# Splitting the row maxima into two bf16 parts on GpSimd instead of VectorE

**Trace summary.** One profiled execution on the slowest core, in us unless ns is written; L12 is line 12 of the kernel. 1 busy time (PEld: TensorE's weight loads), 2 busy tenths in 40 slices (PEclk: granted clock), 3 DMA queues, 4 the chain that ended last, 5 costly groups with the idle time before them and its releaser, 6 DMA issues.

```text
span 224.3 us, 4454 instructions
## 1 busy us (share of the span) xinstructions
PE 163.9 (73%) x1313; PEld 92.5 (41%) x1316; DVE 191.9 (86%) x402; ACT 125.9 (56%) x260; POOL 120.5 (54%) x160
## 2 busy tenths in 40 slices
PE   0516042596999989989989988968988597849941
PEld 0403021264565545545555553533454242315620
DVE  2899999988679989989989989987989567998982
ACT  0324110126878877876877877744658557927901
POOL 8098369645424576575576486678447955030001
PEclk9985555667999999999999999996999679988985
DMA  4599698330533533523534533543000000000025
GB/s 123 139 225 321 230 168 299 70 73 16 153 73 76 168 76 84 158 73 71 165 73 83 159 71 82 154 89 54 4 3 7 0 0 0 3 0 0 0 47 140
DMA packets 33353, 20.94 MB, mean 93 GB/s; under 512 B 3700, under 2 KB 32372, under 8 KB 33332
## 3 DMA queue, kind: packets, MB, share of 16 engines
q1 hardware_dynamic: 31064, 16.90, 32.7%
q0 software_dynamic: 864, 3.28, 4.1%
q10 hardware_dynamic: 1408, 0.56, 1.0%
HBM read 13.13 MB, written 7.34 MB: 91 GB/s over the span
## 4 chain that ended last, share of the span: by engine, by line
DVE 39%; PE 35%; issue 18%; POOL 3%; DMA 1%; DVEq 0%; SPq 0%; POOLq 0%; ACT 0%
DVE max_cols L833 11%; PE pv_ps L992 10%; PE max_ps L960 10%; PE exp_ps L978 7%; DVE w_pow L822 3%; DVE xn L804 2%; PE misc_a L1008 2%; DVE w_pow L819 2%; DVE o_t L766 2%; DVE norm L297 1%; DMA x_sb<-in_x 1%; DVE norm L305 1%; DVE max_parts L749 1%; DVE max_parts L743 1%; DVE xn_sb L716 1%
## 5 line engine op out<-in xcount | busy, mean ns | idle before, releaser
L637 ACT ACTIVATE probs<-exp_ps 128x512 f32<-128x512 f32 x120 | 69.4, 597 | 38.7 <-PE exp_ps L978 37.4
L833 DVE TENSOR_REDUCE max_cols<-max_ps 128x2 f32<-128x512 f32 x120 | 78.9, 676 | 12.6 <-PE max_ps L960 12.0
L960 PE MATMUL max_ps<-k_exp,q_exp 128*128 128x256 bf16 x240 | 49.0, 289 | 25.7 <-DVE max_cols L833 12.7
L978 PE MATMUL exp_ps<-q_exp,k_exp 128*128 128x256 bf16 x240 | 46.7, 280 | 0.4 <-DVE max_cols L833 0.4
L960 PEld LDWEIGHTS max_ps<-k_exp,q_exp 128*128 128x128 bf16 x240 | 17.3, 100 | 54.6 <-DVE max_cols L833 29.9
L992 PE MATMUL pv_ps<-probs,v_ext 128*32 128x256 f32 x512 | 36.2, 403 | 0.1
L978 PEld LDWEIGHTS exp_ps<-q_exp,k_exp 128*128 128x128 bf16 x240 | 23.5, 100 | 6.2 <-issue 2.5
L992 PEld LDWEIGHTS pv_ps<-probs,v_ext 128*32 128x32 f32 x512 | 13.8, 113 | 14.0 <-issue 5.8
L437 POOL TENSOR_TENSOR w_sum<-w_stage,w_pow 128x1024 f32<-128x1024 f32 x6 | 16.0, 2687 | 1.1 <-DVE w_pow L822 1.1
L454 POOL TENSOR_TENSOR parts<-left,parts 128x512 bf16<-128x512 f32 x8 | 9.5, 1188 | 13.0 <-ACT parts L610 13.0
L944 PE MATMUL misc_b<-xn_sb,w_proj 128*128 128x256 f32 (+1 forms) x16 | 7.0, 528 | 12.7 <-DVE xn_sb L716 12.7
(11 more groups left out here) (116 smaller groups left out, 325.0 us busy)
## 6 DMA issues: line engine op xcount, KB each, us to landing
parts_dram<-parts SPq DMA_DIRECT2D x16, 192.0 KB, 2.3
q_exp<-parts_dram SPq DMA_DIRECT2D x16, 192.0 KB
k_exp<-parts_dram SPq DMA_DIRECT2D x16, 192.0 KB
w_stage<-in_w_gating POOLq DMA_DIRECT2D x2, 1024.0 KB, 6.5
parts_dram<-parts SPq DMA_DIRECT2D x16, 128.0 KB, 2.0
ctx_v<-in_ctx SPq DMA_DIRECT2D x16, 64.0 KB, 2.2
parts_dram<-parts SPq DMA_DIRECT2D x16, 64.0 KB, 2.0
w_stage<-in_w_linear POOLq DMA_DIRECT2D x1, 1024.0 KB, 8.1
```

Of the source, the lines that this page charges most:

```text
L637: nc.scalar.activation(probs[:, u % 8, :], scores_ps(k, u)[:], ACT.Exp, scale=SCORE_SCALE).then_inc(exp_done, 1)
L833: nc.vector.tensor_reduce(max_cols[:, s, 2 * h:2 * h + 2], maxima_ps(i, u)[:].rearrange("p (c t) -> p c t", c=KC), AX.X, ALU.max).then_inc ...
L960: mm = nc.tensor.matmul(maxima_ps(i, u)[:, c * T:(c + 1) * T], q_exp[p][:, u * T + c * P:u * T + (c + 1) * P], k_exp[p][:, u * T:(u + 1) * ...
L978: mm = nc.tensor.matmul(scores_ps(i, u)[:, c * T:(c + 1) * T], k_exp[p][:, at + c * P:at + (c + 1) * P], q_exp[p][:, at:at + T], start=Tru ...
```

**Old kernel.**

| What | Value |
|---|---|
| time, median of 3 runs | 224.64 us (224.49 to 230.14) |
| the profiled execution's own time | 226.15 us |
| its span | 224.3 us |
| VectorE busy | 191.9 us (86%) |
| TensorE busy, matmuls | 163.9 us (73%) |
| ScalarE busy | 125.9 us (56%) |
| GpSimd busy | 120.5 us (54%) |
| chain that ended last | VectorE 39%, TensorE 35%, issue 18%, GpSimd 3% |
| all 120 reductions max_cols<-max_ps | 78.9 us, 676 ns each |
| splitting, high part (max_parts<-max_cols), 16 times | 161 / 382 / 1359 ns (least, median, most) |
| splitting, low part (max_parts<-max_cols,max_parts), 16 times | 157 / 166 / 1785 ns |

**Reference program.**

```python
q = _rope(q, d_rope)
k = _rope(k, d_rope)
scores = jnp.einsum('bhqd,bhkd->bhqk', q, k) / jnp.sqrt(jnp.float32(kc))
p_attn = jax.nn.softmax(scores, axis=-1)
out = jnp.einsum('bhqk,bhkd->bhqd', p_attn, v)
...
x = x + jnp.tanh(g_xattn[0]) * _L0_xattn_ref(_layernorm(x, axis=-1), ctx_2048, ...)
x = x + jnp.tanh(g_ffn[0]) * _L0_ffn_ref(_layernorm(x, axis=-1), L0_ffn_w_gating, L0_ffn_w_linear)
```

**Modification.** VectorE's reduction writes the maximum negated. The two functions of VectorE that split the maxima go away. GpSimd gets one function that makes the high part by adding a tile of zeros (rounded to bf16 on the write) and the low part by subtracting the high part. It is called for the first half after rotate_by_cos and the rounding of weights and ahead of residual, and for the second half at the end of the step, behind round_second. The tile of zeros is set once at the start.

```diff
+        no_shift = sb("no_shift", [P, UNITS], F32)
...
+            nc.gpsimd.memset(no_shift[:], 0.0).then_inc(zeroed_p, 1)
...
+            def split_max(i, s):
+
+                pool.wait_ge(reduced, UNITS * i + H * (s + 1))
+                wait(pool, maxt_done, 2 * (i - 1) + s + 1)
+                nc.gpsimd.tensor_tensor(max_parts[:, s, 0, :], max_cols[:, s, :], no_shift[:],
+                                        ALU.add).then_inc(maxpart_ready, 1)
+                pool.wait_ge(maxpart_ready, 4 * i + 2 * s + 1)
+                nc.gpsimd.tensor_tensor(max_parts[:, s, 1, :], max_cols[:, s, :], max_parts[:, s, 0, :],
+                                        ALU.subtract).then_inc(maxpart_ready, 1)
...
                 if is_step(k, -1):
                     round_weights(0, 0)
+                if maxima:
+                    split_max(k + 1, 0)
                 if finish:
                     residual(k - 1)
...
                 if is_step(k, TILES - 1):
                     round_weights(2, 1)
+                if maxima:
+                    split_max(k + 1, 1)
             run_steps(pool, step)
...
-            def max_high(i, s):
-
-                dve.wait_ge(reduced, UNITS * i + H * (s + 1))
-                wait(dve, maxt_done, 2 * (i - 1) + s + 1)
-                nc.vector.tensor_scalar(max_parts[:, s, 0, :], max_cols[:, s, :], -1.0, None,
-                                        ALU.mult).then_inc(maxpart_ready, 1)
-
-            def max_low(i, s):
-
-                dve.wait_ge(maxpart_ready, 4 * i + 2 * s + 1)
-                nc.vector.scalar_tensor_tensor(max_parts[:, s, 1, :], max_cols[:, s, :], -1.0, max_parts[:, s, 0, :],
-                                               ALU.mult, ALU.subtract).then_inc(maxpart_ready, 1)
...
-                                                AX.X, ALU.max).then_inc(reduced, 1)
-                    if u == 0 and exps:
-                        max_low(k, 1)
+                                                AX.X, ALU.max, negate=True).then_inc(reduced, 1)
...
-                    if u == 8 and maxima:
-                        max_high(k + 1, 0)
-                    if u == 9 and maxima:
-                        max_low(k + 1, 0)
...
-                    if u == 15 and maxima:
-                        max_high(k + 1, 1)
```

More of the change, by code:

```diff
@@ L395, in step @@
                         sp.wait_ge(zeroed_v, 3)
-                        sp.wait_ge(zeroed_p, 3)
+                        sp.wait_ge(zeroed_p, 4)
                         for p in range(2):
@@ L504, in round_second @@
                                         ALU.subtract).then_inc(xnb_ready, 1)
-            pool.wait_ge(zeroed_p, 3)
+            pool.wait_ge(zeroed_p, 4)
             pool.wait_ge(b_loaded, 16 * B_DMAS)
```

**Effect.** Slower: a run takes 1.6% more time than it did.

The changed kernel takes 228.16 us (median of 4 runs, 227.84 to 229.27), the kernel before 225.44 us over its 4 runs in the same comparison. The ratio is 1.0161 with a 95% interval of 1.0098 to 1.0225: 1.6% slower. The prediction was 226.8 us with a range of 223.8 to 229.2.

What follows compares the result with a forecast made beforehand. The prediction took TensorE's in-order queue, held back by a late turn of the maxima, as the bound. It summed 224.6 + 2.4 - 0.3 + 0.3 = 227.0 us and forecast 226.8 us, range 223.8 to 229.2.

Steps and rivals of the forecast that it cites:

- The turn moves by 0.6 us a step, to about 104.05: Steady steps: the second half's split behind xn_b, two GpSimd operations of 0.19 us plus handovers, turns the maxima 0.6 us later.
- 0.4 us a step in six steps, 2.4 us: Six steps with xn_b: VectorE's transposes hide part of the later turn, leaving 0.4 us a step, 2.4 us in all.
- Freed time of VectorE brings almost nothing: Steady steps: four small operations leave VectorE, which then waits for TensorE's probability products; almost none of it counted.
- the rival in which half of about 1.0 us a step comes through: VectorE's freed time binds, half comes through in seven steps: about 221 us; chance of faster by over 2% 0.06.
- The start gains 0.3 us: Start: new operations stand behind the same rounding of weights, turns move little, reductions catch up; 0.3 us gained.
- The last step costs 0.3 us: Last step: turn moves some 2.6 us, to about 173.5, but TensorE idled 2.50 us for o_norm; 0.3 us charged.

**Why the prediction was right, and where it was off.**

The main cause of the slowdown is the place of the second half's split in GpSimd's program, behind xn_sum and xn_b, the last two operations of the layer norm there. TensorE works in order and stands still until it can turn those maxima into rows (the turn below). With that split moved ahead of xn_sum, and nothing else changed, the kernel took 225.13 us, 0.9976 of the time of the kernel before (0.9921 to 1.0032), while the change as made takes 1.0161 of it (1.0098 to 1.0225). With only the second half back on VectorE it took 0.9968, and with only the first half back it still took 1.0171.

- *The turn moves by 0.6 us a step, to about 104.05.* Right for the step that was read: 1.89 us after the step's first reduction instead of 1.29, so 0.60 us. It was read from one step alone. In the neighbouring step, whose first reduction begins without a gap of 0.34 us for issue, the turn moves by 1.01 us. GpSimd's operations took 0.22 us each, not 0.19.
- *0.4 us a step in six steps, 2.4 us.* The mechanism was right, the size too small: counted from one xn_b to the next, steps 2 to 5 became 0.71 us longer each (2.86 us in four steps). VectorE's transposes hid only the beginning: in the step that was read TensorE's output projection came 6.32 us after the step's first reduction (109.99) instead of 5.76 (107.89), nearly the whole delay of the turn. The six steps also contain the last one, which the sum charges again with 0.3 us; without that its own terms give 226.6 us, not 227.0, and the forecast of 226.8 us lies between them without a reason.
- *Freed time of VectorE brings almost nothing.* Right. VectorE's busy time fell by 5.1 us and its idle time for TensorE ahead of the reductions rose by 7.1 us (12.6 to 19.7). With the turn in time the kernel is 0.9976 of before, with an interval that holds 1, and its steps 2 to 5 are 0.13 us shorter than before on average. So the rival in which half of about 1.0 us a step comes through did not occur.
- *The start gains 0.3 us.* Not borne out in the profiled execution, where xn_b of step 1 came 0.83 us later; but there the granted clock was lower from 45 to 47 us (0.50 instead of 0.78). The kernel with the second half's split ahead of xn_sum has the same program up to there; its clock was 0.76, its rounding of weights began at 50.13, and the changed kernel's at 51.35, with before's at 50.37. In that kernel xn_b of step 1 came at 85.61, 0.52 us earlier than before. So the lower clock covers the term in the changed kernel's profile, and its size stays open. What the prediction missed is that the place behind the rounding costs: with that one split also moved ahead of it the kernel took 222.51 us, 0.9867 of before (0.9780 to 0.9954), some 1.1% less than without that move. How much of this the clock gave, which was 1.00 instead of 0.50 from 53 to 55 us in the profiled executions, was not measured apart.
- *The last step costs 0.3 us.* The turn moved as forecast: it comes 0.62 us behind the end of xn_b, at 175.26, with 2.46 us of waiting. xn_b of step 7 comes 1.83 us later than before and xn_b of step 6 1.75 us later, so the last step costs under 0.1 us: TensorE still waited 0.37 us for o_norm ahead of the output projection behind the turn.
- *What the sum had no term for:* step 6 gave back 1.94 us (16.16 instead of 18.10). This is an effect of the late split too. At the start of step 6 GpSimd rounds the weights w_up in two long operations, and VectorE scales o_t beside them. In all four kernels in which no split stands between xn_b and that rounding (before, the two with the split moved, and the one with the second half back on VectorE) the scaling ended with the second rounding, 5.63 to 5.65 us after xn_b of step 5 began, and the step took 18.04 to 18.10 us. In the two in which the second half's split stands between them (the changed kernel, and the one with only the first half back on VectorE) the rounding began 0.47 us later after xn_b, the scaling fell between its two operations and ended 3.8 us after xn_b, and the step took 16.16 us. TensorE's output projection, which needs the scaled o_t, began 7.00 us after xn_b in the kernel before and 5.19 us after it in the changed one. The six traces agree on this, but no run moved the rounding alone. The clock is not what counts here: TensorE's granted clock was 0.50, so 1.2 GHz, from 152 to 154 us in the kernel before and 1.00 in the one with the split ahead of xn_sum, and their step took 18.10 and 18.05 us.

So the forecast of 226.8 us was 1.4 us low. The steady steps cost more than it said, and a gain that it had no term for made up a part. That the time lay so near is partly luck.

The scaling's duration goes with GpSimd's rounding. Here VectorE's operation with two inputs in SBUF runs beside it in step 6, first in the kernel before, then in the one with the split moved ahead of xn_sum:

```profile
153.90 4.67 POOL L442 TENSOR_TENSOR w_up<-w_sum,w_pow 128x1024 bf16<-128x1024 f32 x2
...
157.90 0.95 DVE L766 TENSOR_TENSOR o_t<-o_t,inv_sum 128x256 f32<-128x256 f32 x1
```

```profile
152.86 4.67 POOL L444 TENSOR_TENSOR w_up<-w_sum,w_pow 128x1024 bf16<-128x1024 f32 x2
...
154.85 0.63 DVE L836 TENSOR_REDUCE max_cols<-max_ps 128x2 f32<-128x512 f32 x1
...
155.40 2.41 DVE L769 TENSOR_TENSOR o_t<-o_t,inv_sum 128x256 f32<-128x256 f32 x1
```

The changed kernel at the same place:

```profile
158.05 4.86 POOL L444 TENSOR_TENSOR w_up<-w_sum,w_pow 128x1024 bf16<-128x1024 f32 x2
...
160.23 0.45 DVE L769 TENSOR_TENSOR o_t<-o_t,inv_sum 128x256 f32<-128x256 f32 x1
```

The same operation takes 2.41 or 0.95 us when it falls into the second rounding, and ends 0.28 us behind it in both cases; it takes 0.45 us in the changed kernel, where it falls into the middle of the pair (158.05 to 162.91), about the change from one to the other. The reductions, which read PSUM, keep their 0.63 to 0.69 us beside GpSimd. The Trainium skill, page "SBUF — State Buffer", section "SBUF: two separate sides", states that VectorE and GpSimd share a pair of ports as an exclusive lock, for VectorE operations with two SBUF inputs or in a two-port mode, and that the loser waits for the whole instruction. By that rule a stretched operation runs when GpSimd's is over, and the traces agree: the roundings end at 157.53 (152.86 plus 4.67) and, in the kernel before, at 158.57 (153.90 plus 4.67), the scaling at 157.81 (155.40 plus 2.41) and 158.85 (157.90 plus 0.95).

**What to carry to other kernels.**

An operation moved to an engine with idle time costs its place in that engine's program, not only its duration: two operations of 0.22 us a step cost 1.6% because they stood behind 1.6 us of work that their result did not need, and TensorE, which works in order, stood still until they were done. Look for the idle time that the new engine has between the last input and the moment at which the result is wanted (here 0.56 us ahead of xn_sum) and put the operation there. Read the arrival of the result in every kind of step, in the unrolled start too, since one step's slack is not its neighbour's.

**What the runs showed of the hardware.**

- Beside GpSimd's rounding of weights, some of VectorE's small operations between SBUF tiles last until GpSimd's ends. In the kernel before, the 128x16 low part, which has two inputs, took 1.78 us to 52.74, with the rounding ending at 52.72 (50.37 plus 2.35); elsewhere it takes 0.16 us. The high part, with one input, took 1.36 us to 44.07, with the rounding ending at 44.04 (41.70 plus 2.34). But 128x1 operations with one input kept their 0.15 us beside a rounding (179.64, inside 178.88 to 181.23).

```profile
50.37 2.35 POOL L442 TENSOR_TENSOR w_gate<-w_sum,w_pow 128x1024 bf16<-128x1024 f32 x1
...
50.96 1.78 DVE L749 SCALAR_TENSOR_TENSOR max_parts<-max_cols,max_parts 128x16 bf16<-128x16 f32 x1
```

- On GpSimd the same 128x16 operations took 0.22 us, and two that depend on each other start 0.30 us apart (104.99, 105.29). Two of them next to VectorE's operations took 0.27 and 0.25 us.
- A delay does not simply add up: by xn_b of step 5 the changed kernel was 3.69 us behind, and half of that came back in one step, in which GpSimd's two long operations came 0.47 us later against xn_b and VectorE's scaling of o_t fell between them.
- The granted clock at the start differs between kernels whose programs are the same up to there (0.50, 0.76 and 0.50 from 45 to 47 us in the changed kernel and the two with the split moved). The rounding that follows began at 51.35 in the changed kernel and at 50.13 in the one with 0.76.
